# Three stages of a fused attention and mixture-of-experts kernel rearranged together: split-precision queries with the first max pass mixed in, weight products moved into the second attention, half experts pipelined at the end

**Profile.** How to read it: one execution, slowest core, us unless ns; L and a number is a source line. 1 busy time by engine, 2 the same in 40 slices (tenths; PEclk the granted TensorE clock), 3 DMA queues, 4 the chain that set the end, 5 groups by cost and what they waited for, 6 DMA issues and landing times. The chain is left out here.

```text
span 2282.9 us, 27314 instructions
## 1 busy us (share of the span) xinstructions
PE 2162.5 (95%) x8834; PEld 1563.0 (68%) x8834; DVE 1585.0 (69%) x2587; ACT 944.3 (41%) x2525; POOL 1354.7 (59%) x1055
## 2 busy tenths in 40 slices
PE   7899999999999999999999998799999999886998
PEld 5477777777777777777776555566666666544887
DVE  2498888988889888898875326466666666505666
ACT  2244454444444444444544143444444434312332
POOL 0187777877778777787775000677877877602221
PEclk9799999999999999999999999999999999987999
DMA  2100000000000000000011000211111111010111
GB/s 85 54 14 28 28 14 28 14 28 28 15 27 14 28 28 16 26 14 28 24 38 56 39 0 1 88 35 55 47 35 54 46 36 41 1 71 14 49 41 37
DMA packets 14437, 75.61 MB, mean 33 GB/s; under 512 B 1666, under 2 KB 2146, under 8 KB 13058
## 3 DMA queue, kind: packets, MB, share of 16 engines
q1 hardware_dynamic: 14306, 74.00, 9.8%
HBM read 73.08 MB, written 0.92 MB: 32 GB/s over the span
## 5 line engine op out<-in xcount | busy, mean ns | idle before, releaser
L476 POOL TENSOR_TENSOR l_prod<-l_prod 125x256 f32<-125x256 f32 x576 | 416.9, 737 | 283.4 <-DVE l_prod L544 282.3
L544 DVE TENSOR_TENSOR l_prod<-l_side,l_xq 125x512 f32<-125x512 f32 x576 | 394.5, 685 | 55.0 <-PE l_side L679 47.1
L814 POOL TENSOR_TENSOR l_acc<-l_acc,l_probs 125x896 f32<-125x896 f32 x160 | 345.4, 2159 | 82.5 <-ACT l_probs L776 67.0
L678 PE MATMUL l_side<-norm_lo,l_chi 128*125 128x512 f32 x768 | 387.0, 504 | 0.0
L415 ACT ACTIVATE l_probs<-l_slots,mask_bias 125x448 f32<-125x448 f32 x384 | 238.2, 632 | 353.0 <-PE l_slots L618 352.9
L834 DVE TENSOR_TENSOR l_scaled<-l_slots,rk 125x896 f32<-125x896 f32 x192 | 207.0, 1084 | 202.9 <-PE l_slots L890 200.0
L470 POOL TENSOR_TENSOR l_acc<-l_acc,l_probs 125x896 f32<-125x896 f32 x160 | 338.4, 2115 | 0.0
L397 ACT ACTIVATE l_prod_act<-l_prod_act 125x128 f32<-125x128 f32 x768 | 228.0, 298 | 235.5 <-DVE l_prod_act L544 235.5
L901 PE MATMUL l_psO<-l_probs,l_nat 125*128 125x448 f32 x768 | 319.8, 538 | 2.7 <-ACT l_probs L776 2.7
L776 ACT ACTIVATE l_probs<-l_scaled 125x896 f32<-125x896 f32 x192 | 182.7, 952 | 319.2 <-DVE l_scaled L834 295.5
L679 PE MATMUL l_side<-norm_hi,l_chi 128*125 128x512 f32 x768 | 302.8, 394 | 0.0
(11 more groups left out here) (191 smaller groups left out, 3870.9 us busy)
## 6 DMA issues: line engine op xcount, KB each, us to landing
l_nat<-in_ctxN SPq DMA_DIRECT2D x24, 750.0 KB
land<-in_ctxT SPq DMA_DIRECT2D x16, 750.0 KB, 4.1
l_land<-in_ctxT SPq DMA_DIRECT2D x16, 750.0 KB, 10.5
post_we<-in_experts SPq DMA_DIRECT2D x20, 384.0 KB, 3.0
spare<-in_ctxN SPq DMA_DIRECT2D x8, 750.0 KB
pre_wqT<-in_wqT SPq DMA_DIRECT2D x1, 2048.0 KB, 8.0
spare<-in_wo SPq DMA_DIRECT2D x1, 2048.0 KB, 7.8
mid_fac<-in_factors SPq DMA_DIRECT2D x1, 2048.0 KB, 9.1
```

Of the source, the lines that this page charges most:

```text
L476: pool.tensor_tensor(buf[:, :, 0:C // 2], buf[:, :, 0:C // 2], buf[:, :, C // 2:C], ALU.add).then_inc(s.half_sum, 1)
L544: dve.tensor_tensor(to[:, :, :], bank, xt.unsqueeze(1).to_broadcast([KT, 4, C]), ALU.mult).then_inc(s.side_dve, 1)
L678: pe.matmul(bank[0:KT, :], chi[b % 2][:, keys], m.norm_lo[:, cols], start=True, stop=False)
L814: pool.tensor_tensor(acc[:, :], acc[:, :], P[t % NP][:, :], ALU.add).then_inc(s.acc, 1)
```

**Timings so far.**

| what | value |
|---|---|
| time, median of 3 runs | 2283.69 us (2280.13 to 2285.53) |
| the profiled execution's own time | 2284.79 us |
| its span | 2282.9 us |
| busy share PE / PEld / DVE / ACT / POOL | 95 / 68 / 69 / 41 / 59 % |
| mean granted TensorE clock | 0.979 |

**Reference program.**

```python
x = x + _L0_xattn_ref(_layernorm(x), ctx_1024, mask, Wq, Wk, Wv, Wo)        # 16 heads of 128, 8 kv heads, 1500 keys of width 128
x = x + _L0_ffn_ref(_layernorm(x), factors, bias)                           # x @ sum(factors) / sqrt(8) + bias
x = x + _L1_xattn_ref(_layernorm(x), ctx_1024, Wq, Wk, Wv, Wo, gq, gk)      # q and k with an rms norm
x = x + _L1_ffn_ref(_layernorm(x), w_router, we1, we3, we2, ws1, ws3, ws2)  # experts
# the last one:
    probs = softmax(xt @ w_router)                     # 16 experts
    top_w, top_i = top_k(probs, 4); top_w = top_w / sum(top_w)
    cw = zeros((T, E)).at[arange(T)[:, None], top_i].add(top_w)
    g = silu(einsum('td,edh->teh', xt, we1)) * einsum('td,edh->teh', xt, we3)
    moe_out = einsum('teh,ehd->td', g * cw[:, :, None], we2)
    shared = silu(xt @ ws1) * (xt @ ws3) @ ws2
    out = shared / 5 + moe_out * 4 / 5
```

**Patch.**

- before_attention: Wq comes in four pieces; the folded weights and the normed tokens are kept in high and low float32r parts, and each query product is three float32r matmuls in place of one float32 matmul. Layer norm, turns and queries go half by half. Batch 0's context is loaded and split here, its max pass (M, T) is mixed between the queries of the second half, and the shift is made here. first_attention starts with its scores.
- between_layers also loads the first context, the first values, Wv and Wo of the second attention. second_attention makes the eight products Wv Wo at its start (five ahead of the first scores, three behind two tiles of them) and, behind its last batch, the output of the first half of the tokens (32 float32 matmuls).
- after_attention works in 40 half experts. The output of the second half of the tokens stands between the norm and the turns of the first. The four shared experts' units come first, without a router weight, and add up four experts in one bank. The second product of a unit stands behind the first products of the next one. The top 4 are found with an 8-largest and a replace instruction in place of a table of comparisons. The experts are written out instead of a hardware loop.

```diff
@@ before_attention @@
+PRE = [("fold", 0, i) for i in range(8)] + [("gram", 0, g) for g in range(NG)] + [("valid", 0, 0), ("turn", 0, 0), ("turn", 0, 1)]
+PRE += [("q", 0, h) for h in range(4)] + [("turn", 1, 0), ("turn", 1, 1)] + [("q", 0, h) for h in range(4, H)]
+for h in range(H):
+    PRE += [("q", 1, h)]
+    PRE += [("M", 0, 2 * (h - 2)), ("M", 0, 2 * (h - 2) + 1)] if 2 <= h < 2 + NT else []
+    PRE += [("T", 0, 0), ("T", 0, 1)] if h == NT + 2 else []
...
-            sp.dma_start(wqT[:, :, :], a.wqT0).then_inc(s.ld_w0, 16)
             sp.dma_start(wkT0[:, :, :], a.wkT0).then_inc(s.ld_w0, 16)
+            sp.dma_start(wqT[:, 0:4, :], a.wqT0[:, 0:4, :]).then_inc(s.ld_w0, 16)
             sp.dma_start(m.x[:, :, :], a.x).then_inc(s.ld_x, 16)
+            for i in range(1, 4):
+                sp.wait_ge(s.ld_w0, 16 * i + 16)
+                sp.dma_start(wqT[:, 4 * i:4 * i + 4, :], a.wqT0[:, 4 * i:4 * i + 4, :]).then_inc(s.ld_w0, 16)
...
+            sp.wait_ge(s.ready, 8)
+            sp.dma_start(m.land[:, :], a.ctxT[:, 0, :]).then_inc(s.ld_land, 16)
+            sp.dma_start(nat[:, :, :], a.ctxN[0, :, :, :]).then_inc(s.ld_nat, 16)
+            sp.wait_ge(s.ctx_lo, NLOW)
+            sp.dma_start(m.land[:, :], a.ctxT[:, 1, :]).then_inc(s.ld_land, 16)
...
+                    last = pe.matmul(bank[0:KT, 0:HALF], m.chi0[:, KT * t:KT * t + KT], m.qhi0[:, half_of(i % 2)], start=True, stop=True)
...
                     for kc in range(KC):
-                        last = pe.matmul(bank[:, 0:HALF], fold[:, h, kc, :], m.xnT[:, kc, HALF * half:HALF * half + HALF],
-                                         start=kc == 0, stop=kc == KC - 1)
+                        pe.matmul(bank[:, 0:HALF], fold_lo[:, i, kc, :], xhi[:, kc, half_of(half)], start=kc == 0, stop=False)
+                        pe.matmul(bank[:, 0:HALF], fold_hi[:, i, kc, :], xlo[:, kc, half_of(half)], start=False, stop=False)
+                        last = pe.matmul(bank[:, 0:HALF], fold_hi[:, i, kc, :], xhi[:, kc, half_of(half)],
+                                         start=False, stop=kc == KC - 1)
@@ first_attention @@
-            high_parts(0)
-            nat_high(0)
+            exp(0, 0)
             high_parts(1)
-            exp(0, 0)
...
-            for n in STEP_JOBS[-1, 0]:
-                side_job(n)
             for half in range(2):
                 scores_half(0, 0, half)
@@ second_attention @@
+            def fold(i):
+
+                if i >= 4:
+                    before = i - 4 if i < 6 else i - 2
+                    pe.wait_ge((s.fold_act, s.fold_dve)[before % 2], before // 2 + 1)
+                for c in range(2):
+                    last = pe.matmul(fold_bank(i)[:, D * c:D * c + D], m.wvT1[:, 2 * i + c, :], m.vo[:, 2 * i + c, :], start=True, stop=True)
+                last.then_inc(s.fold_pe, 1)
...
+            for i in range(5):
+                fold(i)
             for t in range(LAG):
                 for half in range(2):
                     scores_half(0, 0, t, half)
+            for i in range(5, 8):
+                fold(i)
             batches(pe, body)
+            pe.wait_ge(s.scaled, NT * B)
+            pe.wait_ge(s.o_done, B)
+            values_fold(0, range(0, 4))
             sums(B - 1)
+            values_fold(0, range(4, H)).then_inc(s.y_pe, 1)
+            values_fold(1, range(H)).then_inc(s.y_pe, 1)
@@ between_layers @@
+            sp.dma_start(m.land[:, :], a.ctxT[:, 0, :]).then_inc(s.ld_next, 16)
+            sp.dma_start(m.nat0[:, :, :], a.ctxN[0, :, :, :]).then_inc(s.ld_next, 16)
+            sp.dma_start(m.wvT1[:, :, :], a.wvT1).then_inc(s.ld_next, 16)
+            sp.wait_ge(s.ready, RING.index(("y", 1, 1)) + 1)
+            sp.dma_start(m.vo[:, :, :], a.wo1).then_inc(s.ld_next, 16)
+            sp.wait_ge(s.ld_next, 64)
@@ after_attention @@
+SHARED, NW, NWE, NHID, NPART = 4, 6, 3, 3, 5
+UNITS = [(e, half) for half in range(2) for e in range(SHARED)] + [(e, half) for e in range(SHARED, NEXP) for half in range(2)]
+NU = len(UNITS)
+GROUPS = [(range(0, SHARED), 0), (range(SHARED, 2 * SHARED), 1)] + [(range(u, u + 1), UNITS[u][1]) for u in range(2 * SHARED, NU)]
+SEQ = [("o", 0), ("o", 1), ("y", 0), ("t", 0), ("t", 1), ("y", 1), ("W", 0), ("o", 2), ("o", 3), ("W", 1), ("W", 2), ("W", 3)]
+SEQ += [("t", 2), ("t", 3), ("Y", 0), ("route", 0), ("W", 4), ("W", 5), ("W", 6), ("W", 7), ("W", 8), ("Y", 1)]
+for u in range(2 * SHARED + 1, NU):
+    SEQ += [("W", u), ("Y", u - 7)]
+SEQ += [("Y", len(GROUPS) - 1)]
...
+            for u in range(SHARED, NU):
+                hidden(u)
+                if u > 2 * SHARED:
+                    add_rows(u - 7, 0)
+                hidden_low(u)
+                if u > 2 * SHARED:
+                    add_rows(u - 7, 1)
...
+                    dve.max(best[:, j, :], ex[:, j, :]).then_inc(s.best, 1)
...
+                    dve.match_replace(rest[:, j, :], best[:, j, :], ex[:, j, :], 0.0).then_inc(s.rest, 1)
...
-            experts(pe, body)
```

More of the change, by code:

```diff
@@ L82, in last_of @@
 def last_of(b, kinds):
-    return max(n for t in range(NT) for n in STEP_JOBS.get((b, t), []) if JOBS[n].kind in kinds) if b >= 0 else 2 * NT - 1
+    return max(n for t in range(NT) for n in STEP_JOBS.get((b, t), []) if JOBS[n].kind in kinds)
 ORDER = [("S", 0, 0), ("S", 0, 1), ("S", 1, 0), ("S", 1, 1), ("D", 0, 0), ("E", 0, 0), ("E", 0, 1)]
@@ L193, in _ @@
                 elif kind == "turn":
[L194 to L201, removed]
+                    act.wait_ge(s.ready, n)
@@ new lines, in _ @@
+                    act.activation(xhi[:, i, half_of(half)], bank[:, 0:HALF], ACT.Copy).then_inc(s.x_hi, 1)
+                elif kind == "q" and copied_by(job) == "act":
+                    act.wait_ge(s.ready, n)
+                    act.activation(q_rows(half, i), bank[:, 0:HALF].rearrange("p (b q) -> p b q", q=QS), ACT.Copy).then_inc(s.on_act, 1)
+        @block.gpsimd
+        def _(pool):
+            for i in range(NLOW):
+                pool.wait_ge(s.ctx_hi, 1)
+                cols = slice(S // NLOW * i, S // NLOW * (i + 1))
+                pool.tensor_tensor(m.clo0[:, cols], m.land[:, cols], m.chi0[:, cols].bitcast(F32), ALU.subtract).then_inc(s.ctx_lo, 1)
+            pool.wait_ge(s.q_hi, 1)
+            pool.tensor_tensor(m.qlo0[:, :], q_first, m.qhi0[:, :].bitcast(F32), ALU.subtract).then_inc(s.q_lo, 1)
@@ L1224, in after_attention @@
+        hhi = [sb(f"hhi{i}", [128, HALF], F32R) for i in range(NPART)]
+        hlo = [sb(f"hlo{i}", [128, HALF], F32R) for i in range(NPART)]
         block = ctx.enter_context(nc.Block())
-        def experts(eng, body):
-            body(0, 0, True)
-            body(1, 1, True)
-            with eng.Fori(1, NEXP // 2 - 1) as i:
-                body(2 * i, 0, True)
-                body(2 * i + 1, 1, True)
-            body(NEXP - 2, 0, True)
-            body(NEXP - 1, 1, False)
+        half_of = lambda half: slice(HALF * half, HALF * half + HALF)
@@ L1251, in _ @@
-            sp.wait_ge(s.st_out, 16)
+            for e in range(NEXP):
+                if e >= NWE:
+                    sp.wait_ge(s.w_lo, e - NWE + 1)
+                row = (e + E) % NEXP
+                sp.dma_start(we[e % NWE][:, :], a.experts[row, :, :]).then_inc(s.ld_e, 16)
+                if e + 1 < NEXP:
+                    sp.wait_ge(s.ld_e, 16 * (e + 1))
+            for half in range(2):
+                for i in range(2):
+                    sp.wait_ge(s.add, 4 * (len(GROUPS) - 2 + half) + 2 * i + 2)
+                    tiles = slice(4 * half + 2 * i, 4 * half + 2 * i + 2)
+                    sp.dma_start(out[:, tiles, :], m.x[:, tiles, :]).then_inc(s.st_out, 16)
@@ L1294, in _, with weights_high, tokens_high @@
-            experts(act, body)
+            def weights_high(e):
+                act.wait_ge(s.ld_e, 16 * (e + 1))
+                if e >= NW:
+                    act.wait_ge(s.y, 2 * last_group_of(e - NW) + 2)
+                act.activation(whi[e % NW][:, :], we[e % NWE][:, :], ACT.Copy).then_inc(s.w_hi, 1)
+            def tokens_high(half):
+                for kc in range(KC):
+                    n = 2 * half + kc
+                    act.wait_ge(s.t_pe, n + 1)
+                    act.activation(m.xnT[:, kc, half_of(half)], bank_t(n)[:, 0:HALF], ACT.Copy).then_inc(s.t_act, 1)
+                act.wait_ge(s.t_act, 2 * half + 2)
+                act.activation(xhi[:, :, half_of(half)], m.xnT[:, :, half_of(half)], ACT.Copy).then_inc(s.x_hi, 1)
@@ new lines, in tokens_low @@
+            def tokens_low(half):
+                pool.wait_ge(s.x_hi, half + 1)
+                pool.tensor_tensor(xlo[:, :, half_of(half)], m.xnT[:, :, half_of(half)], xhi[:, :, half_of(half)].bitcast(F32),
+                                   ALU.subtract).then_inc(s.x_lo, 1)
+            weights_low(0)
+            weights_low(1)
+            tokens_low(0)
+            weights_low(2)
+            weights_low(3)
+            tokens_low(1)
+            for e in range(SHARED, NEXP):
```

(90 more changed lines are left out.)

701 lines of the change are left out of this document (393 added, 308 removed).

**Estimate beforehand.** TensorE was taken to bound the two attentions, which keep their inner order; the three stages around them were to give 27, 3 and 61 us, together 91 us less: 2193 us, range 2170 to 2222.

**Effect.** Faster: a run takes 4.3% less time than it did.

The changed kernel takes 2184.89 us (median of 4 runs, 2184.22 to 2185.42) against 2282.39 us for the kernel before, timed again beside it (median of 4, 2280.13 to 2285.53): a ratio of 0.9572, 95% interval 0.9555 to 0.9588, or 97.5 us less. The prediction was 2193 us in a range of 2170 to 2222.

The account below looks back on a forecast made before the run.

Parts of the forecast that it names:

- Last stage: Behind the second attention: output, norm, routing and experts were to take 20 + 6 + 20 + 15 = 61 us less.
- Load and products of Wv and Wo: Last stage: 20 us of load and weight products leave; the output covers the 6 us of normalising ahead of it.
- Norm, routing and first expert: Last stage: of 38 us about 12 us stay (turns, routing matmuls, small waits); with late barrier and shorter tail, 20 us less.
- The wait for the low parts: Last stage, experts: this wait goes, 8.0 of 8.8 us an expert stay, 15 us less over 20 experts.
- First stage: Ahead of the first attention: queries 9 us less at about 39 us, max pass 18 us less, together 27 us.
- loads and folds end about as now: First stage: loads and folds start earlier but end about when they did before, so no gain was counted for them.
- Second attention's start: TensorE idles while context is loaded and split; an early load saves 4 us, folds fill most of the rest: 3 us.
- The strongest way to the other side: Granted clock stays at 0.50 through the written-out experts, doubling their 160 us of matmuls: about 2350 us; slower given 0.02.

**Why the prediction was right.**

The main cause of the 97.5 us is that work which stood between TensorE's stages was taken off its path, three quarters of it in the last stage: with the new first stage undone and all else changed the kernel still takes 2205.1 us of the 2282.4 us of before. TensorE did hardly less: its busy time fell by 33 us in a span that fell by 100 us, and part of the 33 us was matmuls at half clock.

**Last stage: forecast 61 us, the traces show 75.8 us.** The pieces are these.

- Load and products of Wv and Wo, with the normalising behind them: forecast 20 + 6 us. With these put back at the end of the second attention the kernel takes 2212.2 us, 27.3 us more. The size and the way were right: the gap there is 16.7 us at a mean granted clock of 0.59, the products 9.0 us.
- Norm, routing and first expert: I forecast that of 38 us 12 us stay, and took 6 us off the gain for a barrier, less a shorter tail: 20 us. Norm and routing put ahead of the experts cost 14.4 us, and in that run too the stretch is 13.5 us shorter than before, since TensorE no longer waits 11.1 us for GpSimd to make the low parts of the tokens and of the first expert's weights. That is 27.9 us. This is the first mis-sized term: what was left on the path was too much. The barrier that I took off cost 0.9 us. And the routing matmuls took 6.1 us at half clock before, but take 3.06 us without the gap ahead of them. The comparisons that found the four best (14.3 us of VectorE) look like the cause of the gap, but they ended 4 us after the first expert had started.
- The wait for the low parts: forecast 15 us, with 8.0 of the 8.8 us of an expert staying. The pitch after is 7.70 us. With both second products of each of the 16 routed experts put behind the first products again, and VectorE in its old order, the kernel takes 2201.4 us, 16.5 us more, at a pitch of 8.77 us; by (8.79 - 7.70) us an expert the 20 experts are worth an estimated 21.8 us. With the second products put back the pitch is that of before, though the experts are written out instead of looped, so the order of the products is what shortens it. The failed step is the reading of the profile's busy time. 153.9 busy us of 168.1 seemed to say that 8.0 us an expert are work. But a matmul of 256 columns is shown with 0.28 us while the next follows 0.118 us later, so at the start of every gap the profile counts some 0.16 us of pipeline tail as busy. The first matmul behind a gap takes 0.21 us in place of 0.118 us, and a second, shorter pause, of 0.12 us ahead of the first half's second products, is covered by the tail and isn't listed at all. Work is the pitch without gaps: 24 times 0.203 us and 24 times 0.118 us are 7.7 us. The waits of 0.74 us that the profile lists for an expert were 1.09 us of time.
- The tail from the last second product to the end takes 3.9 in place of 6.7 us. Taken singly the pieces (27.3, 14.4, 13.5, 21.8 and 2.8 us) come to 79.8 us, 4 us more than the stage gave. The 21.8 us are an estimate that counts the four shared experts like the routed ones, and no run shows where the 4 us go.

One expert in the kernel before and one after, of the same work; columns as in the stretches above (busy us of PE, PEld, DVE, ACT, POOL, then clock):

```profile
2186.90:2195.65 8.75, 8.09 (x49) 7.24 (x49) 5.81 (x13) 2.98 (x5) 1.85 (x1) 1.00 0.14 45
```

```profile
2103.10:2110.80 7.70, 7.70 (x50) 7.32 (x49) 5.64 (x14) 2.99 (x7) 1.85 (x1) 1.00 0.19 51
```

TensorE is shown with 8.09 busy us for what takes 7.70 us when nothing interrupts it. The clock is 1.00 in both, so it is no part of this difference.

**First stage: forecast 27 us, the traces show 19.4 us, and the run with the old stage put back 20.2 us.** The mechanisms were right. Query products as one float32 matmul again cost 8.1 us (9 forecast): TensorE is busy for 57.5 instead of 48.4 us. The max pass put behind the queries costs 12.9 us and runs at half clock again, VectorE being the one it waits for. The step that failed is "loads and folds end about as now". The first query starts 4.7 us later than before, at 31.5 us, since VectorE has the low parts of folds and tokens to make and the sums of the second half of the norm stand in its queue ahead of them. And TensorE, idle for 3.6 us ahead of it, makes the first 15 query matmuls at half clock, in 5.7 us instead of about 3.0. That and turns between the queries, which I had not priced there, made the queries and the max pass 48.4 us where I had 39 + 5. The turns, shift and barrier left behind them took 2.9 us, where I had 4, and the old stretch was 75.4 us, where I had 48 + 27: 4.7 + 4.4 - 1.1 - 0.4 are the 7.6 us that the stage fell short. I had also read the queries as 31 to 81 us and the max pass as ending at 108 us, while they ran from 26.8 to 75.1 us and on to 102.2 us; this cost nothing, since the 48 us came from the price of a matmul and the 27 us are, by luck, the true length. The serial loads of Wq, which look like the culprit with 11.0 us of TensorE waits, are not: with one load the first query stands at 31.3 us and the kernel takes 2183.7 us, the same within the intervals. That a new order of VectorE would win those microseconds was not tried.

**Second attention's start: forecast 3 us.** The traces show 4.8 us up to the first scores and 1.4 us behind them. The eight products of Wv and Wo that moved there are not the gain but cost nothing: without them the first scores stand at 1414.1 us instead of 1413.7 us. TensorE waited 10.9 us there in the kernel before and waits 6.8 us in the one with the products put back, where the context still comes early: these 4.1 us, of the 4 forecast, are the early load's by the traces, though no run put it back alone.

That the total was close is in part luck: 8 us too much in the first stage took back half of the 15 us too little in the last. The strongest way to the other side, a clock that stays at half through the experts, did not come: they run at a granted clock of 1.00 throughout, and the mean over the kernel rose from 0.979 to 0.996, as the gaps ahead of the slow stretches went.

On the price of the query products: float32 takes 48.3 us for 64 products of 448 columns, 0.755 us each; three float32r matmuls take 3 times 0.203 us. The Trainium skill, page "FP8 and Floating Point Precision", section "TensorE Precision Notes", says that true FP32 takes four passes through the array. The trace agrees in that 0.755 us is four times 0.189 us. The page "TensorE: Matmul & The Clock Gate" of the Trainium skill, section "Back-to-back issue gap", gives N / 2.4 + 2.5 ns for an isolated matmul at full clock, an estimate of 189 ns for 448 and 109 ns for 256 columns, and says that in a stream of weight loads and matmuls both set the spacing. The float32 passes here agree with the formula. The float32r matmuls, with a weight load of 0.17 to 0.19 us each, stand 203 and 118 ns apart, 14 and 9 ns more, and the measurement decides.

**What to carry to other kernels.**

Price a gap by the pitch of a stream without gaps, counted in start times, not by busy time or by the listed waits: the profile books a pipeline's tail as busy, and here 0.74 us of listed wait were 1.09 us of time. Read what ends a wait before naming its cause: 14.3 us of comparisons stood beside the gap ahead of the experts, but GpSimd's splitting ended it. Before taking work off a stage border, look for a neighbour that has slack (the start of the second attention took eight products for nothing) and for what the gap did to the clock of the work behind it. When a second product is moved behind the next first product, fix the helper engine's queue too: a few additions ahead of the low parts raised the cost of the unpipelined order from 16.5 to 38.1 us.

**What the runs showed of the hardware.**

- Short repeated gaps can be free for the clock or not: with 0.86 us of wait in each 8.8 us the granted clock stayed 1.00. With 1.8 us in each 9.7 us it fell to half for a part of every second or third expert, and such an expert took 11.3 us in place of 9.7 us, at a mean of 0.85. In the max pass put behind the queries, where VectorE sets the pace (21 matmuls of 448 columns in 12.6 us), it went to 0.50 and stayed there up to the first scores.
- After a wait of 3.6 us at the start of the queries 15 matmuls ran at half clock (granted 0.50), 0.37 us apart instead of 0.20 us; after a wait of 0.9 us at the same place in the kernel before the clock was 1.00.
- Eight 8-largest instructions on 112 x 20 took 0.74 us together, and eight replacements 1.2 us; the table of comparisons they stand for took 14.3 us of VectorE.
- Routing matmuls of 16 columns: 32 of them 6.1 us at half clock (granted 0.50) and 3.06 us at full clock, so their time, too, follows the granted clock.
